# A decoder layer on one core: where SyncE issues the writes of batch 1 and the reads of stage 2, among the first units' shift rows

## The chip, the cores and the metric

One core of a Trainium2 chip runs the whole kernel. The metric is the device time of one execution in microseconds (us); lower is better. Engines are named as in the profile: PE is TensorE (PEld its weight loads), DVE is VectorE, ACT is ScalarE, POOL is GpSimd, and SP is SyncE, which here does nothing but issue DMAs.

## The reference

One decoder layer over `x` of 4 batches x 256 tokens x 256 features. First comes attention with 32 heads of 8 features, in a sliding window of 128 tokens; then an expert layer with four experts chosen by token id, whose up and down weights are one `ctx` array; then an int8-quantised linear layer. A residual and a layer norm stand behind each of the three.

```python
x = _layernorm(x + _L0_attn_ref(x, Wq, Wk, Wv, Wo))        # 32 heads, window 128
x = _layernorm(x + _L0_xattn_ref(x, tok, ctx, ctx, ctx))   # silu(x Wg) * (x Wu), then Wd, expert by token
x = _layernorm(x + _L0_ffn_ref(x, weight, bias))           # int8 x int8, scales, bias
```

Only the attention's scores, `softmax(q k / sqrt(8))`, matter for the change.

## The kernel before

**Stages and units.** Attention is cut into 8 stages (`st`): a batch `b` of 256 tokens and one half `m` of the heads. Each stage has 4 units of 4 heads, so there are 32 units `u` (`NU`); stage 2 is units 8 to 11. TensorE works `LEAD` = 3 units ahead with the scores: in step `u` it makes the scores of unit `u + 3` (`scores_both`, `scores_own`), VectorE takes their row maxima, TensorE turns the maxima of unit `u + 2` (`turn_shift`), and VectorE copies them to `shift_rows` (`copy_shift`, line 587). In the same step TensorE makes the logits of unit `u` (`logits`, line 876), with the keys' and queries' rows and the shift as two more rows of `qs`; ScalarE takes the exponential, and `weigh` multiplies by the values one step later.

**How q and k reach their layout.** The first stage of the kernel projects q and k (`PROJ`, 8 products of 512 columns) and splits each in three bf16 parts (`parts`). The layout by feature that the scores need is got by a round trip through memory: `write_part(n, r, b)` (line 303) writes part `r` of product `n` for batch `b` to the DRAM tensor `spread` (64 KB), and `stack(st, t)` (line 310) reads the parts of a stage back into `qs` (t = 0) or `ks` (t = 1), three reads of 192 KB each. A `stack` first waits until its three parts have been written. Stage 2 is batch 1, products 0 (q) and 1 (k); stage 3 is batch 1, products 2 and 3.

**Order on SyncE.** All of this is issued by SyncE, in an order written out by hand (`sp`, line 324 on): the loads of `xT`, the writes of batch 0, stacks 0 and 1, the six writes of batch 1 for stage 2 (line 342), stack 2 (lines 345 and 346), and then a loop over the units. In step `u` of that loop SyncE waits until `copy_shift(u)` is done (line 350), moves the two shift rows of unit `u` into `qs` (line 351, the *shift row* of the unit, 4 KB), and issues what is listed for that step: the token ids (`ids`), the other writes, `x`, weights, and from step 6 on, every fourth step, the stack of a later stage. `logits(u)` waits for the shift row of its unit (line 878); `stacked(u)` makes the scores of a unit wait for the stack of its stage.

**What binds the engines together.** `scores_both(u, 0)` waits for `copy_shift(u - 2)`, since the turned maxima lie in the same bank (line 838), and `turn_shift(u)` stands behind `logits(u - 2)` in TensorE's order. So a late shift row of unit `u` holds `logits(u)`, with it `copy_shift(u + 2)`, and through that the scores of unit `u + 4` and the shift row of unit `u + 2`. The steps after attention (projection, norms, experts, int8 layer) of batch `d` are tied to step numbers of the same loop on TensorE, VectorE and ScalarE.

Of the kernel before, what the change touches and what calls it, by code (L numbers as in the profile page):

```python
# [24 lines left out]
P = 128  # L25
B, T, D = 4, 256, 256
N = B * T
# [29 lines left out]
NPART = 3  # L57
# [20 lines left out]
def decoder_layer(nc, xT, x, tok, wqT, wkT, wvT, woT, ctxT, ffw, ffb, out):  # L78
    with ExitStack() as ctx:
# [3 lines left out]
        def sem(name):  # L83
            return ctx.enter_context(nc.semaphore(name))
# [41 lines left out]
        ids = xm[:, 0:2, :, :].rearrange("p e c n -> p (e c n)").bitcast(I32)  # L126
# [32 lines left out]
        in_wv, in_wo, in_ffw, in_bias, in_ids = (sem(n) for n in ("in_wv", "in_wo", "in_ffw", "in_bias", "in_ids"))  # L159
# [83 lines left out]
        def parts_of(d):  # L243


            return [slice(0, DT)] if d < B - 1 else [slice(i, i + 1) for i in range(DT)]
# [16 lines left out]
        def due_parts(u, behind, later=0):  # L263
# [4 lines left out]

        NORMS = [norm for u in range(ALL_STEPS) for norm in
                 [(0, d) for d in due(u, NORM1)] + [(1, n) for _, _, n in due_parts(u, NORM2, LATER)]  # L270
                 + [(2, n) for _, _, n in due_parts(u, NORM3, LATER)]]

        def tokens_of(d, e, chunks):
# [20 lines left out]
        def unit(u):  # L294

            st, g = divmod(u, US)
            b, m = divmod(st, KC)
            first = g // DU * DU * UH
            return b, st % SLOTS, slice(first + g % DU, first + DU * UH, DU), m * HT + first
# [3 lines left out]
        def write_part(eng, n, r, b):  # L303

            _, t, m = PROJ[n]
            eng.wait_ge(part_made[r], n + 1)
            eng.dma_start(spread[t, m, b, r, :, :].rearrange("d (h n) -> (d h) n", n=T),
                          parts[:, t, m, r, b * T:(b + 1) * T]).then_inc(parts_out[t][m][b], 16)

        def stack(eng, st, t):  # L310

            b, m = divmod(st, KC)
            dst, done = ((qs, q_stacked), (ks, k_stacked))[t]
            eng.wait_ge(parts_out[t][m][b], 16 * NPART)
            if st >= SLOTS:
                eng.wait_ge(logits_done, US * (st - SLOTS + 1))
            of_d = spread[t, m, b, :, :, :].rearrange("r d n -> d r n")
            for j in range(NPART):
                rows = of_d if t == 0 else of_d[:, j:j + 1, :].broadcast_to([DK, NPART, HT * T])
                eng.dma_start(dst[BLOCK * j:BLOCK * (j + 1), st % SLOTS, :, :].rearrange("p h n -> p (h n)"),  # L320
                              rows).then_inc(done[st % SLOTS], 16)

        @block.sync
        def _(sp):

            xT_v = xT.rearrange("(c p) n -> p c n", p=P)
            for c in range(KC):
                sp.dma_start(xT_sb[:, c, 0:PAIR], xT_v[:, c, 0:PAIR]).then_inc(in_xT[c], 16)
            sp.dma_start(xT_sb[:, :, PAIR:N], xT_v[:, :, PAIR:N]).then_inc(in_xT[KC], 16)
            sp.wait_ge(onesb_made, 1)  # L330
            sp.dma_start(ks[SHIFT:SHIFT + 2, :, :, :].rearrange("p a h n -> p (a h n)"), onesb[:, :]).then_inc(rows_stacked, 16)

            for n, r in ((0, 0), (1, 0), (0, 1), (0, 2), (1, 1), (1, 2)):
                write_part(sp, n, r, 0)
            stack(sp, 0, 0)
            stack(sp, 0, 1)
            for n in (2, 3):
                for r in range(NPART):
                    write_part(sp, n, r, 0)
            stack(sp, 1, 0)  # L340
            stack(sp, 1, 1)
            for n in (0, 1):
                for r in range(NPART):
                    write_part(sp, n, r, 1)
            stack(sp, 2, 0)
            stack(sp, 2, 1)
            for u in range(NU):

                _, i, heads, _ = unit(u)
                sp.wait_ge(shift_copied, u + 1)  # L350
                sp.dma_start(qs[SHIFT:SHIFT + 2, i, heads, :], shift_rows[:, u % 4, :]).then_inc(shift_stacked[u % 4], 16)


                st, third = divmod(u + 1 - LEAD, US)
                if third == 0 and 1 <= st <= NS - SLOTS:
                    stack(sp, st + SLOTS - 1, 0)
                    stack(sp, st + SLOTS - 1, 1)
                if u == 0:
                    sp.dma_start(ids, tok.rearrange("(o n) -> o n", o=1).broadcast_to([P, N])).then_inc(in_ids, 16)
                if u == 1:  # L360
                    for n in (2, 3):
                        for r in range(NPART):
                            write_part(sp, n, r, 1)
                if u in (3, 4, 5, 7):
                    d = (3, 4, 5, 7).index(u)
                    sp.dma_start(x_sb[:, DT * d:DT * (d + 1), :],
                                 x[d * T:(d + 1) * T, :].rearrange("(t p) d -> p t d", p=P)).then_inc(in_x[d], 16)
                if u == 6:
                    sp.dma_start(wo_sb[:, :, :], woT.rearrange("(c p) n -> p c n", p=P)).then_inc(in_wo, 16)
                if u in (8, 9, 11, 12):  # L370
                    e = (8, 9, 11, 12).index(u)
                    sp.dma_start(ctx_sb[:, e, :, :], ctxT[e, :, :].rearrange("(c p) n -> p c n", p=P)).then_inc(in_ctx[e], 16)
                if u == 13:
                    sp.dma_start(bias_sb[:, :], ffb.rearrange("(o n) -> o n", o=1).broadcast_to([P, D])).then_inc(in_bias, 16)
                if u in (4, 5, 7, 8):
                    n = 4 + (4, 5, 7, 8).index(u)
                    for r in range(NPART):
                        write_part(sp, n, r, 2)
                if u in (11, 12, 13, 15):
                    n = 4 + (11, 12, 13, 15).index(u)  # L380
                    for r in range(NPART):
                        write_part(sp, n, r, 3)
            for d in range(B):
                for tiles in parts_of(d):
                    sp.wait_ge(fin_made, DT * d + tiles.stop)
                    sp.dma_start(out[d * T + tiles.start * P:d * T + tiles.stop * P, :].rearrange("(t p) n -> p t n", p=P),
                                 res[:, 2, tiles, :]).then_inc(stored, 16)
            sp.wait_ge(stored, 16 * (B - 1 + DT))
# [720 lines left out]
```

## Time and profile before

| | us |
|---|---|
| median of 3 runs | 249.12 (247.16 to 250.36) |
| the profiled execution, its own time | 248.68 |
| its span in the profile | 246.4 |

| engine | busy us | share of the span | instructions |
|---|---|---|---|
| PE | 196.0 | 80% | 3856 |
| PEld | 146.2 | 59% | 3856 |
| DVE | 154.2 | 63% | 416 |
| ACT | 81.1 | 33% | 106 |
| POOL | 42.5 | 17% | 54 |

TensorE is the busiest engine, but the shares are means over stages with different limits: the projections and the first round trip through `spread` (to about 33 us), the first units (to about 50 us), the loop over the units with the steps of earlier batches woven in (to about 190 us), and the last batch's steps alone. The chain of the profile follows the work that ended last back to the start; which wait ends last in a stage is read there and in the waits of the engine in that stretch.

### The profile page before, as it was taken

What the parts mean: (1) busy time and instruction counts of PE and PEld (TensorE: products, weight loads), DVE (VectorE), ACT (ScalarE), POOL (GpSimd) and SP (SyncE); (2) the same over time, 40 slices, a digit from 0 to 9 for tenths busy, and PEclk for the clock granted to TensorE, in tenths of its full rate; (3) what the DMA queues carried; (4) which work ended last, traced back from release to release, by engine and by line L of the source; (5) the groups of instructions that cost most, each with busy time, mean ns of one, the idle gap of its engine ahead of it and who ended that gap; (6) DMA issues with size and microseconds to landing.
All of it is one profiled execution on the core that took longest, in us unless ns stands there. A gap on an engine that the chain in (4) does not pass through costs nothing.

```text
span 246.4 us, 8951 instructions
## 1 busy us (share of the span) xinstructions
PE 196.0 (80%) x3856; PEld 146.2 (59%) x3856; DVE 154.2 (63%) x416; ACT 81.1 (33%) x106; POOL 42.5 (17%) x54
## 2 busy tenths in 40 slices
PE   8998820887758877679999987997899895998920
PEld 3346510765647666468777765875686763887700
DVE  3576630488728649743396499539956609579974
ACT  2465200452613623522282262229224340001010
POOL 7000000000000001300041032001511505257312
PEclk9999985599967989979999998999999999799975
DMA  6644636242571562510410230000001000100101
GB/s 188 203 138 144 197 122 197 84 122 82 159 228 54 153 191 65 182 45 3 135 64 3 72 130 4 3 3 3 4 3 46 4 0 0 43 0 4 43 0 43
DMA packets 14969, 19.50 MB, mean 79 GB/s; under 512 B 1747, under 2 KB 13139, under 8 KB 13779
## 3 DMA queue, kind: packets, MB, share of 16 engines
q1 hardware_dynamic: 13298, 17.88, 23.8%
q10 hardware_dynamic: 1632, 1.05, 1.4%
q8 instruction: 31, 0.51, 0.8%
q14 instruction: 8, 0.06, 0.1%
HBM read 14.55 MB, written 4.19 MB: 76 GB/s over the span
## 4 chain that ended last, share of the span: by engine, by line
PE 52%; DVE 14%; issue 13%; DMA 9%; SPq 7%; ACT 2%; POOL 1%; POOLq 0%; DVEq 0%; ACTq 0%
PE cb L983 9%; PE cb L994 9%; PE lg L824 7%; SPq L320 6%; PE obank L908 5%; DMA qs<-shift_rows 5%; DMA spread<-parts 4%; PE s_both L841 4%; PE lg L817 2%; PE obank L911 2%; DVE am L291 2%; PE obank L922 2%; PE s_own L824 2%; PE ca L775 1%; PE s_both L817 1%
## 5 line engine op out<-in xcount | busy, mean ns | idle before, releaser
L469 ACT ACTIVATE probs<-lg 128x1536 f32<-128x1536 f32 x32 | 46.4, 1450 | 96.5 <-PE lg L817 96.4
L561 DVE TENSOR_REDUCE negmax<-s_both 128x2 f32<-128x320 f32 x64 | 31.4, 490 | 54.3 <-PE s_both L817 51.6
L824 PE MATMUL lg<-qs,ks 74*32 74x160 bf16 (+4 forms) x1024 | 29.2, 229 | 13.0 <-DMA qs<-shift_rows 11.1
L416 POOL TENSOR_TENSOR rstd<-veps,half 128x2 f32<-128x2 f32 (+1 forms) x14 | 9.8, 700 | 158.1 <-DVE veps L642 158.1
L824 PEld LDWEIGHTS lg<-qs,ks 74*32 74x32 bf16 x1024 | 23.0, 103 | 16.6 <-DMA qs<-shift_rows 11.5
L841 PE MATMUL s_both<-ks,qs 72*32 72x160 bf16 x512 | 24.8, 249 | 4.2 <-DVE shift_rows L587 3.1
L908 PE MATMUL obank<-probs,v_aug 128*32 128x256 f32 x256 | 23.5, 417 | 2.8 <-DVE o_tok L599 1.2
L817 PE MATMUL lg<-tri,identb 128*32 128x128 bf16 x384 | 25.6, 234 | 0.0
L994 PE MATMUL cb<-ctx_sb,am 128*128 128x256 f32 x96 | 24.1, 406 | 1.6 <-DVE am L291 1.6
L561 DVE TENSOR_REDUCE negmax<-s_own 128x4 f32<-128x512 f32 x32 | 21.8, 681 | 4.6 <-PE s_own L817 4.5
L983 PE MATMUL cb<-xm,ctx_sb 128*128 128x256 f32 x96 | 23.9, 405 | 0.0
L994 PEld LDWEIGHTS cb<-ctx_sb,am 128*128 128x128 f32 x96 | 18.8, 202 | 5.9 <-DVE rest L704 1.2
L983 PEld LDWEIGHTS cb<-xm,ctx_sb 128*128 128x128 f32 x96 | 19.0, 204 | 3.7 <-issue 1.2
L841 PEld LDWEIGHTS s_both<-ks,qs 72*32 72x32 bf16 x512 | 11.9, 97 | 12.9 <-issue 11.0
L824 PE MATMUL s_own<-ks,qs 72*32 72x32 bf16 (+3 forms) x512 | 14.4, 205 | 6.3 <-issue 6.3
L817 PE MATMUL s_both<-tri,identb 128*32 128x128 bf16 x256 | 18.9, 233 | 0.0
L291 POOL TENSOR_TENSOR am<-rest,expert 128x512 f32<-128x512 f32 (+1 forms) x10 | 13.0, 1322 | 26.3 <-DVE rest L704 26.3
L817 PEld LDWEIGHTS lg<-tri,identb 128*32 128x32 bf16 x384 | 17.0, 103 | 0.2 <-issue 0.2
L911 PE MATMUL obank<-probs,v_aug 128*32 128x128 f32 x256 | 15.5, 292 | 0.0
L824 PEld LDWEIGHTS s_own<-ks,qs 72*32 72x32 bf16 x512 | 10.1, 100 | 6.7 <-issue 6.7
L911 PEld LDWEIGHTS obank<-probs,v_aug 128*32 128x32 f32 x256 | 11.1, 118 | 4.5
L871 PE MATMUL s_both<-identb,shift 128*8 128x128 bf16 x64 | 9.6, 232 | 4.7 <-issue 4.2
(141 smaller groups left out, 320.4 us busy)
## 6 DMA issues: line engine op xcount, KB each, us to landing
qs<-spread SPq DMA_DIRECT2D x24, 192.0 KB
ks<-spread SPq DMA_DIRECT2D x24, 192.0 KB
spread<-parts SPq DMA_DIRECT2D x48, 64.0 KB, 3.7
x_sb<-x SPq DMA_DIRECT2D x4, 256.0 KB, 4.1
ctx_sb<-ctxT SPq DMA_DIRECT2D x4, 256.0 KB, 5.3
y_out<-res SPq DMA_DIRECT2D x3, 256.0 KB, 2.1
xT_sb<-xT SPq DMA_DIRECT2D x2, 256.0 KB, 3.7
xT_sb<-xT SPq DMA_DIRECT2D x1, 512.0 KB, 6.4
```

Source lines behind the costliest of these rows:

```text
L291: eng.tensor_tensor(am[:, e, chunks, :], hid[:, chunks, :], tokens_of(d, e, chunks.stop - chunks.start), ALU.mult).then_inc(done, 1)
L320: eng.dma_start(dst[BLOCK * j:BLOCK * (j + 1), st % SLOTS, :, :].rearrange("p h n -> p (h n)"), rows).then_inc(done[st % SLOTS], 16)
L416: pool.tensor_tensor(rstd[:, k, tiles], veps[:, k, tiles], half[:, tiles], ALU.pow).then_inc(rstd_made, 1)
L469: nc.scalar.activation(probs[:, u % 3, :], lg[:, :, :].rearrange("p a b -> p (a b)"), ACT.Exp, scale=SCALE).then_inc(probs_made, 1)
L561: dve.tensor_reduce(dst, scores, AX.X, ALU.max, negate=True).then_inc(max_taken, 1)
L817: mm = pe.matmul(place(g), identb[:, g * Q4:(g + 1) * Q4], moving, start=False, stop=True, skip_group_check=True)
L824: pe.matmul(place[g * Q4:(g + 1) * Q4, cols], stationary[:, g * Q4:(g + 1) * Q4], moving[:, cols], start=first, stop=False, skip_group_che ...
L841: pe.matmul(s_both[g * Q4:(g + 1) * Q4, n * WIN:(n + 1) * WIN], q[:, 2 * half_of_heads + n, W + g * Q4:W + (g + 1) * Q4], k[:, 2 * half_of ...
L908: pe.matmul(obank[n * Q4:(n + 1) * Q4, 0:T], values(n, 0), probs[:, u % 3, n * T:(n + 1) * T], start=(behind == 0), stop=False, skip_group ...
L911: mm = pe.matmul(obank[n * Q4:(n + 1) * Q4, W:T], values(n, 1), probs[:, u % 3, UH * T + n * W:UH * T + (n + 1) * W], start=False, stop=Tr ...
L983: mm = pe.matmul(dst, ctx_sb[:, e, c, f * P:(f + 1) * P], xm[:, e, c, :], start=(c == 0 and e == 0), stop=(c == KC - 1 and e == E - 1))
L994: mm = pe.matmul(dst, am[:, e, f, i * P:(i + 1) * P], ctx_sb[:, e, f, :], start=(f == 0 and e == 0), stop=(f == KC - 1 and e == E - 1))
```

## The change

Six writes and six reads that stood ahead of SyncE's loop over the units move into its first steps, and three transfers of those steps move by one or two steps. What is read and written, and the waits of each transfer on its own data, stay as they are.

```diff
             stack(sp, 1, 0)
             stack(sp, 1, 1)
-            for n in (0, 1):
-                for r in range(NPART):
-                    write_part(sp, n, r, 1)
-            stack(sp, 2, 0)
-            stack(sp, 2, 1)
             for u in range(NU):
...
                 if u == 0:
-                    sp.dma_start(ids, tok.rearrange("(o n) -> o n", o=1).broadcast_to([P, N])).then_inc(in_ids, 16)
-                if u == 1:
-                    for n in (2, 3):
+                    for n in (0, 1):
                         for r in range(NPART):
                             write_part(sp, n, r, 1)
+                if u == 1:
+                    stack(sp, 2, 0)
+                if u == 2:
+                    stack(sp, 2, 1)
+                if u == 3:
+                    sp.dma_start(ids, tok.rearrange("(o n) -> o n", o=1).broadcast_to([P, N])).then_inc(in_ids, 16)
+                if u in (2, 3):
+                    for r in range(NPART):
+                        write_part(sp, u, r, 1)
                 if u in (3, 4, 5, 7):
```

SyncE's order from stack 1 on is then: shift row 0, six writes; shift row 1, three q reads of stage 2; shift row 2, three k reads of stage 2, three writes; shift row 3, `ids`, three writes, `x` of batch 0; shift row 4 and so on as before.

## Rows read from the trace of the kernel before

**Rows 1.** The page: span, engines, instruction queue (transfers, MB), token ids' transfer (us to landing).

```profile
span 246.4 us, 8951 instructions
...
PE 196.0 (80%) x3856; PEld 146.2 (59%) x3856; DVE 154.2 (63%) x416; ACT 81.1 (33%) x106; POOL 42.5 (17%) x54
...
q8 instruction: 31, 0.51, 0.8%
...
xm<-tok SPq DMA_DIRECT2D x1, 512.0 KB, 7.2
```

**Rows 2.** TensorE's waits, 33 to 61 us: total us, times, longest.

```profile
PE lg L824 <- DMA qs<-shift_rows: 9.7, 1, 9.7
```

**Rows 3.** The chain in order of time: start, us, what.

```profile
37.37 5.65 DMA qs<-shift_rows
...
82.79 6.63 DMA qs<-shift_rows
```

**Rows 4.** SyncE's timeline: start, us, line, transfer, count.

```profile
22.96 2.05 SPq L320 DMA_DIRECT2D qs<-spread  x3
...
27.12 2.81 SPq L307 DMA_DIRECT2D spread<-parts  x6
33.21 2.05 SPq L320 DMA_DIRECT2D qs<-spread  x3
...
37.37 0.67 SPq L351 DMA_DIRECT2D qs<-shift_rows  x1
...
60.27 2.52 SPq L320 DMA_DIRECT2D qs<-spread  x3
...
78.52 2.12 SPq L320 DMA_DIRECT2D qs<-spread  x3
...
97.06 2.12 SPq L320 DMA_DIRECT2D qs<-spread  x3
```

**Rows 5.** VectorE's timeline: the copies to shift_rows of units 0, 1, 2 and 4.

```profile
28.66 0.27 DVE L587 COPY shift_rows<-s_both 8x256 bf16<-8x256 bf16 x1
...
32.32 0.27 DVE L587 COPY shift_rows<-s_both 8x256 bf16<-8x256 bf16 x1
...
45.57 0.27 DVE L587 COPY shift_rows<-s_both 8x256 bf16<-8x256 bf16 x1
...
51.50 0.27 DVE L587 COPY shift_rows<-s_both 8x256 bf16<-8x256 bf16 x1
```

**Rows 6.** TensorE's timeline: logits 0, 2 and 3, and a later stall.

```profile
43.06 0.46 PE L824 MATMUL lg<-qs,ks 74*32 74x160 bf16 x8 [9.66 <-DMA qs<-shift_rows]
...
49.84 0.23 PE L824 MATMUL lg<-qs,ks 74*32 74x160 bf16 x1
...
52.89 0.32 PE L824 MATMUL lg<-qs,ks 74*32 74x160 bf16 x8
...
70.43 0.40 PE L824 MATMUL s_own<-ks,qs 72*32 72x32 bf16 x10 [3.71 <-issue]
```

**Rows 7.** Busy times by window: us, engines busy (instructions), clock, DMA share, GB/s.

```profile
43.04:46.87 3.83, 2.93 (x96) 2.66 (x100) 1.19 (x5) 1.45 (x1) 0.00 (x0) 0.50 0.44 137
50.31:54.46 4.15, 3.37 (x140) 2.41 (x129) 3.92 (x13) 2.37 (x3) 0.00 (x0) 1.00 0.42 123
54.46:59.45 4.99, 3.38 (x124) 2.38 (x125) 4.40 (x16) 2.24 (x2) 0.00 (x0) 1.00 0.39 118
59.45:63.28 3.83, 3.82 (x123) 2.96 (x123) 2.52 (x9) 1.61 (x2) 0.00 (x0) 1.00 0.37 97
63.28:70.42 7.14, 3.22 (x129) 2.49 (x126) 3.13 (x9) 2.79 (x5) 0.00 (x0) 0.95 0.69 204
70.42:75.27 4.85, 4.84 (x123) 4.16 (x126) 2.70 (x8) 1.45 (x1) 0.00 (x0) 0.50 0.52 153
79.83:83.78 3.95, 3.13 (x124) 2.56 (x125) 2.74 (x9) 2.04 (x2) 0.00 (x0) 1.00 0.44 139
99.99:106.03 6.04, 3.17 (x124) 2.43 (x125) 4.42 (x9) 2.30 (x3) 2.28 (x2) 1.00 0.56 185
```

## The prediction

> **What bounds the kernel now.** I read the page first, then TensorE's waits in the first units, then the chain of waits in order of time, then SyncE's and VectorE's timelines, and last the busy times by window. The page shows TensorE at 80% of a span of 246.4 us [rows 1]; that is a mean, and says nothing on the stage that the change touches. TensorE's waits say it: between 33 and 61 us its one large wait is 9.7 us, for the transfer of a shift row into `qs` [rows 2]. It stands ahead of logits 0, which start at 43.06 after 9.66 us of idle, so TensorE was ready at 33.40 [rows 6]. The chain shows why: that row is issued at 37.37 and lands 5.65 later [rows 3]. And it is issued so late because SyncE had first to issue six writes (from 27.12), wait until they had landed (33.21), and issue six reads (to 37.37) [rows 4], while the shift itself was copied at 28.66 + 0.27 = 28.93 [rows 5]. So this stage is bound by SyncE's order, and the row also flies behind the six reads.
>
> **The change, part by part.** *Shift row 0.* SyncE is done with stack 1 at 27.12, so row 0 goes out when its copy is done, at 28.95 in place of 37.37, 8.4 earlier. Its landing is bounded by what is ahead of it in the queue. Row 0 lands now at 43.02, which is 9.8 after the first of the six reads ahead of it (33.21); the row at 82.79 lands at 89.42, 10.9 after the first of its six (78.52) [rows 3, 4]. Stack 1's first read is at 22.96 [rows 4], so row 0 will land at 32.8 to 33.9. I take logits 0 at 33.5, 9.6 earlier than now: all but 0.1 of the wait goes.
>
> *The six writes* cost SyncE 2.81 [rows 4], from 29.65 to 32.46. They are hidden, as copy 1 is done only at 32.32 + 0.27 = 32.59 [rows 5]; without that cover row 1 would be late by up to 2.8. Row 1 goes out at 32.6 behind writes alone. It lands at 33.3 at the earliest (its issue of 0.67 alone) and at 39.2 at the latest (6.63 as the row at 82.79); I take 35.5, as six writes issued from 27.12 had landed by 33.21, 6.1 later, and these start at 29.65.
>
> *TensorE's pace.* From logits 0 to the start of the next window are 196 matmuls and weight loads [rows 7], one unit. A window of 246 takes 3.83 at the full clock without an idle stretch [rows 7], so a unit takes 3.0. Logits 1 could start at 36.5 (row 1 is there), logits 2 at 39.5, logits 3 at 42.5.
>
> *The reads of stage 2.* The q reads need three of the writes: they start at about 34.0 (the first three of six, a little after row 1), at the latest at 29.65 + 6.1 = 35.7, and take SyncE 2.05. Copy 2 comes 1.93 after logits 0, as copy 4 does after logits 2 (51.77 against 49.84) [rows 5, 6], so at 35.4, and row 2 goes out at 36.1, behind three reads: half of 9.8 to 10.9 after 34.0 is 38.9 to 39.5, as logits 2 want it. The k reads then take SyncE from 36.8 to 38.8, the writes of product 2 half of 2.81 to 40.2, and row 3 goes out there, though its copy is done some 2 us earlier. It lands 9.8 to 10.9 after 34.0, at 43.8 to 44.9. By the rows alone, logits 3 would thus start at 43.8 to 44.9 in place of 52.89 [rows 6]: 8.0 to 9.1 gained, 6.3 if the reads start at 35.7.
>
> *What is late next: TensorE's code.* Some of TensorE's stalls are put down to "issue", like the 3.71 us at 70.43, in the middle of a run of equal matmuls whose data had long been there [rows 6]. They come at equal counts: 7712 matmuls and weight loads and 31 transfers of the instruction queue [rows 1] are 249 for each, and the windows from 54.46 on hold 249, 246, 255, 249, 249 and 249 [rows 7]: they are cut where TensorE resumed, at 63.28 and 75.27 where the count came round without a stall, and so is 50.31. I read this as blocks of code, each fetched while the one before it runs. A block takes 3.83 to 4.99 with little in the queues, but 7.14 and 6.04 where it starts 3.0 and 2.9 us after the first read of a stack (63.28 after 60.27, 99.99 after 97.06); where it starts 1.3 after it (79.83 after 78.52) it takes 3.95 [rows 4, 7]. Today the stack 2 reads pass while TensorE waits for row 0, so no block pays for them. After the change a block starts at 33.5 + 3.0 = 36.5, the counterpart of 46.87 (196 counts after logits 0 in both), and 2.5 after the first q read. Its price lies between 3.95 and 7.14; 2.5 is nearer to the slow two, and I take 6.3. It ends at 42.8, in the middle of logits 2, where the counterpart now ends at 50.31. Row 3 is there before logits 3 want it (2.6 after, as 52.89 after 50.31: 45.4). The next block takes 4.15 now; after a stall like the one at 70.43 the granted clock was 0.50, 1.2 GHz, and a block took 4.85 [rows 7]. I take 4.6: 47.4, against 54.46 now. Gained: **7.1**.
>
> The Trainium skill (Runtime: NRT & Kernel Launch, section Instruction fetch mechanics) says that code comes in blocks of 256 instructions, fetched while the current one runs, and that crossing a block is mostly hidden. The trace agrees with the block, and differs on the hiding where stack reads are in flight; by the rule the gain would be the 8.5 of the rows alone, by the row it is 7.1.
>
> *What else moves.* Row 4 goes out when copy 4 is done, 1.46 after 42.8 (51.77 after 50.31), at 44.3, behind `ids`, which needs 7.2 to land [rows 1] and is issued at about 41: 48.2. Logits 4 now come a unit after 52.89, near 56, and then near 49. Had it 6.63 from issue, 50.9, some 2 us would go again. Stage 2's reads, landed by 45 to 47, are first wanted by the scores of unit 8, made in step 5, after 47.4; the writes of products 2 and 3 are wanted by stack 3, now issued at 60.27 [rows 4], then at 53; `ids` later still, in step 6. So these cost nothing; were one late beyond its cover, step 5 or 6 would be late by as much. From step 4 on SyncE's order is the old one, and every later step hangs on unit numbers, so I let the rest move by the same 7.1.
>
> *Sum.* The profiled execution took 248.68, 0.44 below the median of 249.12: 248.68 - 7.1 = **241.6**.
>
> **The rivals.**
>
> *Code comes in time.* If the block from 36.5 takes about 4, the rows set the pace: 8.0 to 9.1, so 240.2 (239.6 to 240.7). For it: the block at 79.83 ran its 3.95 just behind a stack's first reads. Against it: two of the three blocks that met a stack paid 6 us or more. The Trainium skill (DMA: Bandwidth & Descriptors, section Queues, rings and completion order) says that each DMA engine goes round between its queues packet by packet, by which a block of code would not stand behind a whole stack; the blocks of 7.14 and 6.04 do not bear that out here.
>
> *Both blocks are slow.* The one after 42.8 runs beside `ids`, nine writes' rest and `x`, and may take 7.14 as well: 36.5 + 14.3 = 50.8 against 54.46, 3.7 gained, 245.0. Against it: the blocks beside `x` and writes now take 4.15 and 4.99.
>
> *Rows slip instead.* Each of rows 1 to 4 lands 6.63 after its issue, behind whatever stands ahead of it, and each holds the copy that the row two later needs. Row 1 lands at 39.2, copy 3 follows at 41.1; row 2 at 42.7, copy 4 at 44.6; row 3, issued at 41.1, at 47.7; row 4 at 51.2 with logits 4, against 56: 5 gained. With the slow blocks on top of it little is left; about 247, no change that a measurement can tell.
>
> *Slower.* TensorE's clock. It was 0.50 around the present wait and for the block after the stall at 70.43; such a block costs 1.0 more (4.85 against 3.83 [rows 7]). If several short stalls in place of one long one keep TensorE at 1.2 GHz, the gain of 7.1 is used up after seven blocks, and the kernel is slower by 2% after twelve, a third of its 31. Against it: the block at 79.83 ran at 1.00 again, one block behind 75.27.
>
> **How the numbers follow.** Chances: my sum 0.48, code in time 0.24, both blocks slow 0.16, rows slip 0.08, slower 0.04. A measurement here tells about 2%, 5 us, from no change. Below 244.1 lie my sum, code in time and half of the slow blocks: faster 0.80; the rest of those and the slipping rows: same 0.16; slower 0.04. My sum's own range is 240.7 to 243; for 8 in 10 I go from 239.2, the best of the rows, to 244.9, the slow blocks.
>
> **What would show it.** Shift row 0 issued at about 29, and TensorE's wait for it gone; logits 0 near 33.5. An idle stretch put down to "issue" of 2 to 3 us inside logits 2, ending near 42.8 (right), or logits 3 held by a shift row until 43.8 to 44.9 with no such stretch (code in time). The end of the third block near 47.4, and everything behind it 7 us earlier. I am wrong if a shift row of units 1 to 4 makes TensorE wait over 3 us, if the stack 2 reads start after 35.7, or if a later stretch takes longer than now.

## The result and the profile after

The changed kernel takes 238.94 us (median of 4 runs, 238.58 to 239.41) against 248.66 for the kernel before: ratio 0.9591, 95% interval 0.9538 to 0.9644. Measured a second time, it was 241.23 (238.15 to 244.85) against 249.76: ratio 0.9632, 0.9499 to 0.9766. By the medians it gains 8.5 to 9.7 us, where 7.1 was forecast; the two intervals overlap, so the two measurements do not contradict each other. The first median lies 0.26 below the low end of the range, so the range missed. Single executions of one kernel spread over up to 10 us in the later runs, so a ratio is given only with its interval, and medians without one are read loosely.

The page of the changed kernel answers to [rows 1]; its profiled execution took 238.58.

```profile
span 236.3 us, 8951 instructions
...
PE 194.0 (82%) x3856; PEld 143.8 (61%) x3856; DVE 153.9 (65%) x416; ACT 81.0 (34%) x106; POOL 42.5 (18%) x54
...
q8 instruction: 31, 0.51, 0.9%
```

TensorE does the same work, and 10.1 us of the span are gone, of which its busy time lost only 2.0: the rest was waiting. Its waits for shift rows from 27 to 61 us answer to [rows 2]:

```profile
PE lg L826 <- DMA qs<-shift_rows: 2.1, 2, 1.3
```

The one wait of 9.7 is two waits of together 2.1. SyncE's timeline answers to [rows 4]: start, us, line, transfer.

```profile
23.88 2.53 SPq L320 DMA_DIRECT2D qs<-spread  x3
...
29.89 0.68 SPq L346 DMA_DIRECT2D qs<-shift_rows  x1
30.61 2.79 SPq L307 DMA_DIRECT2D spread<-parts  x6
33.55 0.65 SPq L346 DMA_DIRECT2D qs<-shift_rows  x1
34.33 2.12 SPq L320 DMA_DIRECT2D qs<-spread  x3
36.49 0.66 SPq L346 DMA_DIRECT2D qs<-shift_rows  x1
37.19 2.00 SPq L320 DMA_DIRECT2D ks<-spread  x3
...
40.68 0.66 SPq L346 DMA_DIRECT2D qs<-shift_rows  x1
...
45.19 0.65 SPq L346 DMA_DIRECT2D qs<-shift_rows  x1
...
52.19 2.12 SPq L320 DMA_DIRECT2D qs<-spread  x3
54.41 2.02 SPq L320 DMA_DIRECT2D ks<-spread  x3
```

Row 0 goes out at 29.89 in place of 37.37. This execution runs 0.92 late from the first stage on (stack 1's first read at 23.88, before at 22.96). The change does not touch what comes ahead of that read, and the kernel before, profiled a second time, has it at 23.78. So the 0.92 has to be taken off each of these times before they are held against the prediction. TensorE's timeline answers to [rows 6]: logits 0, 2 and 3, two stalls, and logits 7.

```profile
34.02 0.23 PE L826 MATMUL lg<-qs,ks 74*32 74x160 bf16 x1
...
40.48 0.32 PE L826 MATMUL lg<-qs,ks 74*32 74x160 bf16 x8 [0.80 <-DMA qs<-shift_rows]
...
45.01 0.32 PE L826 MATMUL lg<-qs,ks 74*32 74x160 bf16 x8 [1.31 <-DMA qs<-shift_rows]
...
51.31 0.41 PE L910 MATMUL obank<-probs,v_aug 128*32 128x256 f32 x2 [1.13 <-issue]
...
59.54 0.30 PE L826 MATMUL s_own<-ks,qs 72*32 72x32 bf16 x10 [0.97 <-issue]
...
62.98 0.46 PE L826 MATMUL lg<-qs,ks 74*32 74x160 bf16 x8 [2.66 <-DMA qs<-shift_rows]
```

Logits 0 start 9.04 earlier than before, logits 3 start 7.88 earlier (52.89 before). The windows of TensorE's code, cut at the same counts as [rows 7]: us, PE and PEld busy (instructions), and at the end clock, DMA share, GB/s.

```profile
37.12:41.02 3.90, 2.86 (x126) 2.34 (x125) 2.47 (x7) 1.45 (x1) 0.00 (x0) 1.00 0.57 186
41.03:45.69 4.66, 3.12 (x132) 2.34 (x125) 3.40 (x11) 1.71 (x2) 0.00 (x0) 1.00 0.81 247
55.13:59.53 4.40, 3.22 (x129) 2.50 (x126) 3.13 (x9) 2.79 (x5) 0.00 (x0) 1.00 0.61 188
```

The first two are the windows that the prediction priced at 6.3 and 4.6. They end at 45.70 in place of 54.46: 8.76 gained by then, in spite of the late start. The first one holds the wait of 0.80 for row 2, the second the 1.31 for row 3. The third is the counterpart of the 7.14 from 63.28 [rows 7]; it took 4.40.

### The profile page after: what moved, and what is told of

It reads as the page before. It is cut to its first block, busy times and chain, and to the rows that moved or that the text cites. A ratio compares the mean times of both kernels' runs of the same rounds, so it can differ in the third digit from the quotient of the medians.

```text
span 236.3 us, 8951 instructions
## 1 busy us (share of the span) xinstructions
PE 194.0 (82%) x3856; PEld 143.8 (61%) x3856; DVE 153.9 (65%) x416; ACT 81.0 (34%) x106; POOL 42.5 (18%) x54
## 4 chain that ended last, share of the span: by engine, by line
PE 44%; DVE 16%; SPq 13%; DMA 12%; issue 10%; POOL 1%; ACT 1%; ACTq 0%; POOLq 0%; DVEq 0%
PE cb L996 10%; PE cb L985 10%; SPq L320 6%; DMA qs<-shift_rows 5%; PE lg L826 5%; PE obank L910 4%; SPq L307 4%; PE s_both L843 3%; DMA wq_sb<-wqT 3%; DMA ks<-spread 3%; DVE negmax L563 2%; DVE am L291 2%; SPq L346 2%; PE obank L913 2%; PE lg L819 2%
## 5 line engine op out<-in xcount | busy, mean ns | idle before, releaser
L826 PE MATMUL lg<-qs,ks 74*32 74x160 bf16 (+4 forms) x1024 | 28.2, 223 | 8.5 <-DMA qs<-shift_rows 6.5
L826 PEld LDWEIGHTS lg<-qs,ks 74*32 74x32 bf16 x1024 | 21.7, 100 | 12.4 <-DMA qs<-shift_rows 7.6
L843 PE MATMUL s_both<-ks,qs 72*32 72x160 bf16 x512 | 24.2, 247 | 5.1 <-DVE shift_rows L589 3.6
L910 PE MATMUL obank<-probs,v_aug 128*32 128x256 f32 x256 | 23.0, 411 | 3.2 <-DVE o_tok L601 1.9
L819 PE MATMUL lg<-tri,identb 128*32 128x128 bf16 x384 | 24.4, 228 | 0.5 <-issue 0.5
L985 PE MATMUL cb<-xm,ctx_sb 128*128 128x256 f32 x96 | 23.4, 399 | 0.0
L843 PEld LDWEIGHTS s_both<-ks,qs 72*32 72x32 bf16 x512 | 11.4, 96 | 13.8 <-issue 12.2
L819 PE MATMUL s_both<-tri,identb 128*32 128x128 bf16 x256 | 18.2, 231 | 0.0
L819 PEld LDWEIGHTS lg<-tri,identb 128*32 128x32 bf16 x384 | 15.8, 100 | 0.9 <-issue 0.9
L873 PE MATMUL s_both<-identb,shift 128*8 128x128 bf16 x64 | 9.0, 223 | 3.8 <-issue 3.1
L283 POOL TENSOR_TENSOR xm<-xT_sb,expert 128x512 f32<-128x512 f32 x8 | 10.0, 1268 | 11.3 <-ACT xT_sb L494 7.8
```

The source lines that it names most:

```text
L283: eng.tensor_tensor(xm[:, e, :, :], x1T[:, :, d * T:(d + 1) * T], tokens_of(d, e, KC), ALU.mult).then_inc(done, 1)
L819: mm = pe.matmul(place(g), identb[:, g * Q4:(g + 1) * Q4], moving, start=False, stop=True, skip_group_check=True)
L826: pe.matmul(place[g * Q4:(g + 1) * Q4, cols], stationary[:, g * Q4:(g + 1) * Q4], moving[:, cols], start=first, stop=False, skip_group_che ...
L843: pe.matmul(s_both[g * Q4:(g + 1) * Q4, n * WIN:(n + 1) * WIN], q[:, 2 * half_of_heads + n, W + g * Q4:W + (g + 1) * Q4], k[:, 2 * half_of ...
L910: pe.matmul(obank[n * Q4:(n + 1) * Q4, 0:T], values(n, 0), probs[:, u % 3, n * T:(n + 1) * T], start=(behind == 0), stop=False, skip_group ...
L985: mm = pe.matmul(dst, ctx_sb[:, e, c, f * P:(f + 1) * P], xm[:, e, c, :], start=(c == 0 and e == 0), stop=(c == KC - 1 and e == E - 1))
```

## Experiments

Two theories were to be told apart. *Rows*: SyncE's order gets each of the first shift rows out between the transfers, and what a row waits for is the reads that stand ahead of it. *Code*: with the rows out of the way, TensorE's blocks of code are what is late beside stack reads, as the prediction had it. Besides, either row 0 alone or all the moves together could carry the gain.

**Row 0 alone.** The kernel before with its writes and reads of stage 2 behind shift row 0:

```diff
-            for n in (0, 1):
-                for r in range(NPART):
-                    write_part(sp, n, r, 1)
-            stack(sp, 2, 0)
-            stack(sp, 2, 1)
             for u in range(NU):
...
                 if u == 0:
+                    for n in (0, 1):
+                        for r in range(NPART):
+                            write_part(sp, n, r, 1)
+                    stack(sp, 2, 0)
+                    stack(sp, 2, 1)
                     sp.dma_start(ids, tok.rearrange("(o n) -> o n", o=1).broadcast_to([P, N])).then_inc(in_ids, 16)
```

> The kernel before with one thing moved: shift row 0 goes out ahead of the six writes and the six reads of stage 2; all else stays in its old order, so shift row 1 now stands behind all twelve. If the issue of row 0 alone carries the gain: logits 0 near 33.5 and the time near 240. If what counts is that every one of the first rows gets out between the transfers: logits 0 near 33.5, then a new wait of TensorE of 5 to 8 us at logits 1 for shift row 1 (issued near 39, landing near 44.5), and a gain of only 2 to 3.5 us in all (245 to 247).

Measured: 245.89 (242.95 to 248.67), ratio 0.9814, 0.9694 to 0.9933. Logits 0 start at 34.01 as in the changed kernel, and logits 1 pay:

```profile
34.01 0.32 PE L824 MATMUL lg<-qs,ks 74*32 74x160 bf16 x8
...
46.40 0.46 PE L824 MATMUL lg<-qs,ks 74*32 74x160 bf16 x8 [9.24 <-DMA qs<-shift_rows]
```

The wait has moved on by one unit, nearly whole. The median lies 3.5 below that of the kernel before beside it (249.35), the interval allows a gain of 0.7 to 3.1%. To free one row is not enough.

**Rows 0 and 1 free, six reads ahead of row 2.**

```diff
                 if u == 1:
                     stack(sp, 2, 0)
-                if u == 2:
                     stack(sp, 2, 1)
```

> The changed kernel with the q and k reads of stage 2 both in step 1, so that shift row 2 stands behind six reads in place of three. If splitting the reads over two steps matters: row 2 is issued near 38.6 and lands near 44, TensorE waits some 4 to 5 us for it at logits 2 (0.8 in the changed kernel), row 3 waits no longer, and the time is 2.5 to 4 us above the changed kernel (about 242). If the split is free, the time is that of the changed kernel within 1 us. If k reads queued ahead of TensorE's code slow the code, a stall of 1 us or more stands in logits 2 or its masks besides.

Measured: 242.92 (240.92 to 244.55), ratio 0.9748, 0.9653 to 0.9844, with one wait in the first units, where it was expected:

```profile
45.72 0.46 PE L825 MATMUL lg<-qs,ks 74*32 74x160 bf16 x8 [4.76 <-DMA qs<-shift_rows]
```

So the medians of the ladder are 249, then 245.9 with row 0 ahead, 242.9 with rows 0 and 1, and 239 to 241 with the reads split as well. The intervals of row 0 alone, of rows 0 and 1, and of the second measurement of the changed kernel overlap, so the size of each step in time is not shown. What the traces show is where the wait goes: each step takes it away from one row and, unless the transfers are split, hands it to the next.

**The token ids and the writes of products 2 and 3** back in steps 0 and 1:

```diff
-                if u == 3:
+                if u == 0:
                     sp.dma_start(ids, tok.rearrange("(o n) -> o n", o=1).broadcast_to([P, N])).then_inc(in_ids, 16)
-                if u in (2, 3):
-                    for r in range(NPART):
-                        write_part(sp, u, r, 1)
+                if u == 1:
+                    for n in (2, 3):
+                        for r in range(NPART):
+                            write_part(sp, n, r, 1)
```

> The changed kernel with the token ids back in step 0 and the writes of products 2 and 3 both back in step 1, where they were before. If only the place of the six writes and six reads of stage 2 matters, the time is that of the changed kernel within 1.5 us. If these transfers also hold up the rows: shift row 1 then waits behind 512 KB of ids, row 2 is issued 3 us later, TensorE waits 2 to 4 us more at logits 1 and 2, and the time is 2 to 4 us above the changed kernel.

Measured: 241.46 (238.43 to 242.56), ratio 0.9613, 0.9506 to 0.9719, beside 0.9632 for the changed kernel on the same chip: no difference can be told from the times. In the profile the rows of units 2 and 3 do make TensorE wait 3.05 and 2.35, and logits 3 start at 49.77, against 45.01 and 46.26 in the two profiles of the changed kernel. The spans (240.3 against 236.3 and 238.6) leave room for a loss, so that these moves are worth nothing is not shown.

**Is "issue" code?** Later places of TensorE's stream moved by 128 instructions, by more and smaller warm-up matmuls:

```diff
-WARM = 8
+WARM = 72
-                pe.matmul(ca[:, :], warm[:, 0:P], warm[:, :], start=True, stop=True)
+                pe.matmul(ca[:, 0:56], warm[:, 0:P], warm[:, 0:56], start=True, stop=True)
```

> The changed kernel with 72 warm-up matmuls of 56 columns in place of 8 of 512, so 128 more matmuls and weight loads stand ahead of everything else in TensorE's stream and nothing else differs. If the stalls put down to issue come from code arriving in blocks of about 249 such instructions, they move by half a block: the stalls in s_own, weigh and logits at 51.3, 59.5, 70.3, 74.5 and 96.9 of the changed kernel are gone from these places and others stand half a block earlier or later. If they come from the work at these places, they stay. The time should be that of the changed kernel within 2 us in both cases.

The stalls at `weigh` (1.13 at 51.31 in the changed kernel) and in `s_own` (0.97 at 59.54) are gone from there, and stand in the logits, half a block away:

```profile
49.69 0.32 PE L826 MATMUL lg<-qs,ks 74*32 74x160 bf16 x8 [1.43 <-issue]
...
58.21 0.30 PE L826 MATMUL lg<-qs,ks 74*32 74x128 bf16 x11 [0.56 <-issue]
...
65.07 0.46 PE L826 MATMUL lg<-qs,ks 74*32 74x160 bf16 x8 [4.20 <-DMA qs<-shift_rows]
```

So they hang on the place in the instruction stream, not on the work: the reading as blocks of code holds. The records of DMA packets in the traces say the same. The stalls of 3.71 (before, at 70.43), 1.13 and 0.97 (changed kernel) and 1.43 (here) ended 1.5, 1.2, 1.3 and 1.3 after a packet of 16 KB of the instruction queue had ended. (A stall of 1.9 at `turn_shift`, also put down to issue, stands at the same work in both, and so is something else.) The time was 244.8 with runs from 238.56 to 247.1, too wide for the 2 us that were expected, and says nothing. The third row matters below: the code came sooner, and shift row 7 made TensorE wait longer.

**Both kernels again.** The kernel before and the changed kernel, unchanged, for a second profile.

> The kernel before, profiled a second time. If the windows of TensorE's code have a price set by the stack reads in flight, the stall inside s_own at the count reached at 70.43 us comes back at about 3.7 us and that window takes about 7.1; if the first profile caught one bad execution, the stall is well under it (1 to 2 us) at the same count, and the window takes 4.4 to 5.5. Either way the wait for shift row 0 is 9 to 10.5 us and the time lies within 247 to 251.

> The changed kernel once more, beside the kernel before on the same chip. If its gain is that of the first units' rows, carried rigidly to the end, the ratio is again 0.955 to 0.966 and the second profile shows logits 0 within 1 us of 34, waits of under 2 us for shift rows 2 and 3, and the window of TensorE's code that ends in logits 2 at about 4 us. If that window was short by luck, it takes 5 us or more here.

The kernel before (250.09) waits 10.6 for row 0, and has the dear window at the same count:

```profile
65.08:72.15 7.07, 3.15 (x128) 2.42 (x126) 3.10 (x8) 2.72 (x5) 0.00 (x0) 0.97 0.62 179
```

The changed kernel's second profile (240.78), first the reads of stages 2 and 3, then the windows:

```profile
34.82 2.12 SPq L320 DMA_DIRECT2D qs<-spread  x3
...
52.59 2.58 SPq L320 DMA_DIRECT2D qs<-spread  x3
55.27 2.02 SPq L320 DMA_DIRECT2D ks<-spread  x3
...
37.31:42.24 4.93, 2.94 (x122) 2.50 (x125) 2.55 (x7) 1.45 (x1) 0.00 (x0) 0.95 0.60 184
42.25:46.89 4.64, 4.19 (x135) 3.69 (x128) 3.11 (x10) 1.82 (x2) 0.00 (x0) 0.68 0.91 249
55.71:62.79 7.08, 3.15 (x128) 2.42 (x126) 3.11 (x8) 2.72 (x5) 0.00 (x0) 0.96 0.67 204
```

and TensorE's timeline there, logits 2, the end of the stall in the third window, and logits 7:

```profile
41.62 0.37 PE L826 MATMUL lg<-qs,ks 74*32 74x160 bf16 x8 [1.75 <-DMA qs<-shift_rows]
...
62.80 0.40 PE L826 MATMUL s_own<-ks,qs 72*32 72x32 bf16 x10 [3.72 <-issue]
63.97 0.46 PE L826 MATMUL lg<-qs,ks 74*32 74x160 bf16 x8
```

Beside the reads of stage 2 the window takes 3.90 and 4.93, in neither profile near 6.3, and of the 4.93 a wait of 1.75 for row 2 is part. Beside those of stage 3 it took 4.40 once and 7.08 once, with the same program: that one is dear or not by execution.

**No row to wait for.** The logits leave the shift rows out (72 rows in place of 74, no wait) and the exponential is scaled down; SyncE waits for the last rows at its end instead:

```diff
-                q, k = (t[0:DEEP, i, heads, :] for t in (qs, ks))
-                pe.wait_ge(shift_stacked[u % 4], 16 * (u // 4 + 1))
+                q, k = (t[0:SHIFT, i, heads, :] for t in (qs, ks))
-                                     ACT.Exp, scale=SCALE)
+                                     ACT.Exp, scale=SCALE * 0.25)
```

> The changed kernel whose logits neither wait for the shift rows nor read them (72 rows in place of 74, the exponential scaled down so that it stays finite): the shift by the row maxima is left out of the softmax, while SyncE still issues every row. Only code and data of the stages can hold TensorE now. If the landing of the rows sets the pace of units 2 to 16, their 6.5 us of waits go and the time is 4 to 8 us below the changed kernel. If the blocks of code are as dear beside stack reads as the prediction priced them, the waits come back as stalls put down to issue, 2 to 4 us at each stack, and the time stays within 2 us of the changed kernel.

Measured: 240.1 (234.42 to 242.23), beside 248.29 for the kernel before. The median is that of the changed kernel, but four executions that spread over 8 us can't exclude a gain of some us. The profile, of the execution of 242.23, says more: no row can make TensorE wait, and its stalls put down to issue from 27 to 104 us are 16.5 together. The changed kernel has 6.6 of these and 6.5 of row waits in its first profile, 11.9 and 3.0 in its second. The reads of stage 2 and the first of stage 3, and the windows beside them:

```profile
34.07 2.12 SPq L320 DMA_DIRECT2D qs<-spread  x3
...
36.94 2.00 SPq L320 DMA_DIRECT2D ks<-spread  x3
...
52.70 2.12 SPq L320 DMA_DIRECT2D qs<-spread  x3
...
37.48:41.84 4.36, 2.70 (x126) 2.30 (x126) 2.01 (x6) 1.45 (x1) 0.00 (x0) 1.00 0.58 163
55.91:63.46 7.55, 2.79 (x127) 2.10 (x125) 3.11 (x8) 2.28 (x4) 0.00 (x0) 1.00 0.77 217
```

The second branch of the expectation came true for the later units, and the code theory has its due there. For the first block it has not: 4.36 with no row to wait for, a stall of 1.44 put down to issue at its end included.

**Six reads ahead of the first block.** The kernel without row waits, with the reads of stage 2 together in step 1 (the edit of the second experiment on that kernel).

> The kernel without row waits (the shift left out of the softmax, as there) and with the q and k reads of stage 2 both in step 1, so that the block of code that ends in logits 2 meets six reads and no row hides it. If a block of code is dear because six reads stand ahead of it, and was cheap in the changed kernel because only three did, that block takes 5.5 to 7.2 us here (4.4 without the change of place). If the number of reads ahead does not matter, it takes 4 to 5 us again.

```profile
33.90 2.12 SPq L320 DMA_DIRECT2D qs<-spread  x3
36.06 2.02 SPq L320 DMA_DIRECT2D ks<-spread  x3
...
36.65:41.01 4.36, 2.70 (x126) 2.30 (x126) 2.21 (x7) 1.45 (x1) 0.00 (x0) 1.00 0.58 180
```

4.36 again, to the hundredth. But the edit altered less than was meant. The first k read went out 0.59 before the block's start (36.06, 36.65), and without the edit 0.54 before it (36.94, 37.48), as the block had come later there; so nearly the same reads stood ahead, and this pair decides nothing by itself. Stage 3 in the changed kernel says more: with the first k read 0.72 ahead the block took 4.40, with 0.44 ahead it took 7.08. So how many reads have been issued when a block starts does not tell the cheap ones from the dear ones. (The one time, 244.94, stands beside 250.96 for the kernel before.)

**A faster version.** The same split for the later stages:

```diff
                 if third == 0 and 1 <= st <= NS - SLOTS:
                     stack(sp, st + SLOTS - 1, 0)
+                if third == 1 and 1 <= st <= NS - SLOTS:
                     stack(sp, st + SLOTS - 1, 1)
```

> The changed kernel with the same split carried on: for stages 3 to 7 too, the q reads stay behind one unit's shift row and the k reads go behind the next. If shift rows 7 and 11, which in the changed kernel wait 2.7 and 1.7 us behind six reads, are held by those reads, these waits go and the time is 2 to 4 us below the changed kernel (235 to 237). If TensorE is held there by its code instead, the waits turn into stalls put down to issue and the time stays within 1.5 us.

> The changed kernel with the split carried on to stages 3 to 7, once more and in more rounds. If the first measurement holds, the time lies between 229 and 238 with a median near 234, below both the kernel before (249) and the changed kernel (239 to 241).

First 233.71 (228.61 to 238.46); measured again 235.5 (229.42 to 237.0), ratio 0.9306, 0.9227 to 0.9386. It beats both kernels: the interval lies below those of the changed kernel. From 27 to 104 us, TensorE's waits for rows and the dearest ones put down to issue, in the second measurement:

```profile
PE s_own L827 <- issue: 4.2, 2, 3.2
PE s_both L874 <- issue: 3.2, 4, 1.9
...
PE lg L827 <- DMA qs<-shift_rows: 1.3, 2, 0.7
```

The row waits have gone from 6.5 to 1.3 (2.8 in the first measurement); one stall of 3.2 in `s_own` stays.

> The kernel before with its first units left as they were, and only the stacks of stages 3 to 7 split: q reads behind one unit's shift row, k reads behind the next. If what the change gains in the first units and what this split gains later are separate, logits 0 still wait 9 to 10.5 us and the time is 5 to 9 us below the kernel before (241 to 245). If the split only pays after the change, it is within 2 us of the kernel before.

Alone, on the kernel before, that later split gave 244.0 (242.35 to 245.54), 4.3 below the median beside it, ratio 0.9847, 0.9783 to 0.9912; logits 0 still wait 10.9. The product with the change's own 0.9591 to 0.9632 is 0.944 to 0.948, and both together measured 0.9306. So nothing suggests that one gain eats the other; with intervals this wide, that they simply add up is not shown.

In three steps of two reads each, for all stages:

```diff
+                    for t, js in (((0, (0, 1)),), ((0, (2,)), (1, (0,))), ((1, (1, 2)),))[third]:
+                        stack(sp, st + SLOTS - 1, t, js)
```

> The changed kernel with the six reads of stages 2 to 7 in three steps, two reads behind each of three shift rows. If what a row waits is proportional to the reads ahead of it, no shift row makes TensorE wait over 0.5 us in steps 1 to 16 and the time is at or below that of q and k in two steps (234 to 237). If the later landing of the last reads is what then counts, the scores of units 8 or 12 wait for ks in place of the logits, and the time is above it.

Measured: 235.9 (233.54 to 240.54), ratio 0.9400, 0.9304 to 0.9496: no gain over two steps that can be told. Rows still waited up to 2.1, against what was expected, and scores waited 0.9 for late `ks`.

## Why the prediction was wrong

**Right: the wait goes, and where the rows then stand.** With the late start of 0.92 taken off, row 0 went out at 28.97 (28.95 forecast), logits 0 started at 33.1 (33.5), the q reads at 33.4 (34.0), row 2 at 35.6 (36.1), row 3 at 39.8 (40.2), row 4 at 44.3 (44.3). Rows 2 and 3 made TensorE wait 0.80 and 1.31. Logits 3 were forecast for 43.8 to 44.9 "by the rows alone", and started at 44.1. The ladder shows that it is these rows: free row 0 alone, and row 1 waits 9.24; free rows 0 and 1, and row 2 waits 4.76.

**Wrong: the price of the block of code that starts at 36.5.** The step that failed is "Its price lies between 3.95 and 7.14; 2.5 is nearer to the slow two, and I take 6.3". It took 3.90 and 4.93 in two profiles of the changed kernel, and 4.36 in two kernels where no row could hold it. That term is 1.4 to 2.4 too high, and the 7.1 by about as much too low. Behind it stood a rule drawn from three windows: a block that starts 3.0 or 2.9 after a stack's first read is dear, one that starts 1.3 after it is not. That rule does not hold. Beside stage 2 blocks started 2.79, 2.49, 3.41 and 2.75 after the first read and took 3.90, 4.93, 4.36 and 4.36; beside stage 3 one at 2.94 took 4.40, and those at 3.12 and 3.21 took 7.08 and 7.55. The rival "code in time" is what the traces show: logits 3 held by row 3 until 44.1, with no stall of 2 to 3 in logits 2. It had been given 0.24 against 0.48, and its 8.0 to 9.1 holds the 8.5 of the second measurement, not the 9.7 of the first. The Trainium skill (Runtime: NRT & Kernel Launch, section Instruction fetch mechanics) says that crossing a block of code is mostly hidden. Beside stage 2 the trace agrees in the main (one stall of 0.3 put down to issue from 36 to 46 us in the first profile after); beside stage 3 it does not (3.72 in `s_own` in the second).

**Why the row of before misled.** The 7.14 of the stage 3 window was taken as what code costs, but behind the same reads stood shift row 7. Take the time from stage 3's first read to logits 7, which need row 7, issued behind the six reads. In the changed kernel it is 62.98 - 52.19 = 10.8, with 0.97 of code stall and 2.66 of row wait. In its second profile it is 63.97 - 52.59 = 11.4, with 3.72 of code and no row wait; with the code moved half a block 65.07 - 54.28 = 10.8, with 0.56 and 4.20; without row waits 64.42 - 52.70 = 11.7, with 4.48 of code. In the kernel before it was 71.60 - 60.27 = 11.3. In these five, row and code come after the same reads, the more the one is charged the less the other is, and the sum hardly changes; with row 0 alone ahead, the reads together, and the ids back it was 11.7, 10.9 and 11.7. Read so, much of the 7.14 stood in place of a wait that row 7 would have caused. It is not so every time: in the kernel before's second profile both were charged, one behind the other, and logits 7 came 74.79 - 61.89 = 12.9 after the first read.

```profile
61.89 2.80 SPq L320 DMA_DIRECT2D qs<-spread  x3
...
72.16 0.41 PE L824 MATMUL s_own<-ks,qs 72*32 72x32 bf16 x9 [3.71 <-issue]
...
74.79 0.46 PE L824 MATMUL lg<-qs,ks 74*32 74x160 bf16 x8 [1.39 <-DMA qs<-shift_rows]
```

In the kernel without row waits and with six reads together it was 66.09 - 52.49 = 13.6. The prediction did let the later of row and code decide when logits 3 start, so it did not add the two up. And at stage 2 the block was cheap with no row in the way, so this exchange says why a price from stage 3 was unsafe, not why the block of stage 2 cost less.

**The range.** Its fast end, 239.2, is called the best of the rows, which by the prediction's own sum is 248.68 - 9.1 = 239.6; either way it left no room for what the later units do. From the second window's end to the end of the span the first profile after gained 1.3 more (8.76 to 10.1), the second nothing that counts (7.57, then 7.8). The 8.5 of the second measurement may be the rows alone, and the 9.7 of the first the rows and a good draw behind 46 us; that is a reading, and the overlapping intervals do not ask for one.

**The other rivals.** Both blocks slow: no, 4.66 and 4.64 for the second. Rows slip: no, at most 1.75 for one of rows 1 to 4 in the two profiles. Slower by the clock: no, the mean granted clock was 0.936 against 0.911. After the wait of 1.75 the next block ran at 0.68 on average and took 4.64, no longer than the 4.66 at 1.00. One of the prediction's own signs of being wrong did come, that a later stretch takes longer than now: in the first profile the block from 45.70 took 5.60, and its counterpart 4.99 [rows 7]. The block from 59.54, with the 2.66 for row 7 in it, took 6.96, against 4.85.

**Open.** Why a block beside stage 3's reads takes 4.4 in one execution and 7.1 in the next, while one beside stage 2's stays at 3.9 to 4.9. Neither the lag behind the first read nor the number of reads issued tells them apart, as the figures above show. By the packet records the instruction queue's next packet began 1.45 to 2.13 after the block's start in the cheap ones, and 4.33 to 4.81 after it in those of 7.07 to 7.55; what made it begin late was not tried.

## What to carry to other kernels

Where a small transfer that many engines wait for shares a queue with large ones, put each small one out as soon as its data is there and split the large ones between them; freeing only the first small one hands the wait to the second. Two waits behind the same traffic often stand in for each other and are then not to be added: ask of each stall what would have been charged at that point without it, and price it at the difference. And a price read from one execution's window is one draw; its spread belongs in the range, and a rule for when it is due, drawn from three windows, is a guess until more windows bear it out.

## What was not expected of the hardware

The stalls put down to "issue" can be moved by 128 warm-up instructions: 1.13 at `weigh` and 0.97 in `s_own` went, 1.43 and 0.56 came half a block away. Such a window took 4.40 and 7.08 us in two executions of one program. And with every row wait out of the loop (6.5 us in one profile) the median was still 240.1, and in the profile stalls put down to issue (16.5 in place of 6.6 and 11.9) had taken the place of the rows.
